# Row maxima of two heads in one VectorE operation over two adjacent PSUM banks

## The edit

The two banks of the score products become one tensor of two banks. The products of heads 2p and 2p + 1 are issued together, and one reduction takes both heads (two in the causal layer, each over both heads). Its semaphore counts pairs: the products of a pair wait until the whole pair before it has been reduced. The places of the products and of the maxima in the lists of both engines move with it. The work around them keeps its own order. The two operands of the reduction, `row` and `max_pair`, are views of the same values as before.

```diff
--- before.py
+++ after.py
@@ -233,7 +233,8 @@
     turn = bank("turn")
     work = [bank("work0"), bank("work1")]
     attended = bank("attended")
-    max_scores = [bank("max_scores0"), bank("max_scores1")]
+    max_pair = ctx.enter_context(nc.psum_tensor("max_pair", [P, 2, 512], F32))
+    max_scores = [max_pair[:, i, :] for i in range(2)]
     prob_scores = [bank("prob_scores0"), bank("prob_scores1")]
     hid_banks = [[max_scores[0], max_scores[1], work[1]], [prob_scores[0], prob_scores[1], attended]]
 
@@ -820,18 +821,18 @@
                         last = dve.tensor_copy(kT[b][r][own, 0:3, :], src[own])
                 last.then_inc(qkT_dve, 1)
 
-            def maxima(m, b, hd):
-                dve.wait_ge(max_mm, count(l, HEADS, m, hd + 1))
-                scores = max_scores[hd % 2]
+            def maxima(m, b, pair):
+                dve.wait_ge(max_mm, count(l, HEADS, m, 2 * pair + 2))
+                row = row_max[b][:, :, 2 * pair:2 * pair + 2].rearrange("p t r -> p r t")
                 if l < DEPTH:
-                    dve.tensor_reduce(row_max[b][:, :, hd], scores[:, 0:2 * WIDE].rearrange("p (t k) -> p t k", t=2),
+                    dve.tensor_reduce(row, max_pair[:, :, 0:2 * WIDE].rearrange("p r (t k) -> p r t k", t=2),
                                       AX.X, ALU.max).then_inc(max_done, 1)
                 else:
-                    dve.tensor_reduce(row_max[b][:, 0:1, hd], scores[:, 0:P], AX.X, ALU.max)
-                    dve.tensor_reduce(row_max[b][:, 1:2, hd], scores[:, P:P + N], AX.X, ALU.max).then_inc(max_done, 1)
+                    dve.tensor_reduce(row[:, :, 0], max_pair[:, :, 0:P], AX.X, ALU.max)
+                    dve.tensor_reduce(row[:, :, 1], max_pair[:, :, P:P + N], AX.X, ALU.max).then_inc(max_done, 1)
 
             def set_max(m, b):
-                dve.wait_ge(max_done, count(l, HEADS, m, HEADS))
+                dve.wait_ge(max_done, count(l, HEADS // 2, m, HEADS // 2))
                 row = q_stack[b][:, :, :, MAXROW]
                 dve.scalar_tensor_tensor(row, row_max[b][:, :, :], -1 / SS, row, ALU.mult, ALU.add).then_inc(max_set, 1)
 
@@ -864,33 +865,27 @@
                     norm_apply(x_stage, x_image, b)
                 if has_next:
                     turned(next_one, 1 - b, 1)
-                    maxima(next_one, 1 - b, 0)
                 if has_x:
                     x_out(x_stage, x_image, b)
                 if has_next:
-                    maxima(next_one, 1 - b, 1)
-                    maxima(next_one, 1 - b, 2)
+                    maxima(next_one, 1 - b, 0)
                     v_low(next_one, 1 - b)
                 if has_done:
                     o_out(done)
                 if has_next:
-                    maxima(next_one, 1 - b, 3)
-                    maxima(next_one, 1 - b, 4)
-                    maxima(next_one, 1 - b, 5)
+                    maxima(next_one, 1 - b, 1)
+                    maxima(next_one, 1 - b, 2)
                 if has_done:
                     residual(done)
                 if has_ahead:
                     qk_low(ahead, b, 0)
                 if has_next:
-                    maxima(next_one, 1 - b, 6)
-                    maxima(next_one, 1 - b, 7)
-                    maxima(next_one, 1 - b, 8)
-                    maxima(next_one, 1 - b, 9)
+                    maxima(next_one, 1 - b, 3)
                 if has_ahead:
                     qk_low(ahead, b, 1)
                 if has_next:
-                    maxima(next_one, 1 - b, 10)
-                    maxima(next_one, 1 - b, 11)
+                    maxima(next_one, 1 - b, 4)
+                    maxima(next_one, 1 - b, 5)
                     set_max(next_one, 1 - b)
                     q2_out(next_one, 1 - b)
 
@@ -1111,7 +1106,7 @@
                 if hd == 0:
                     pe.wait_ge(qkT_dve, count(l, 2, m, 2))
                     pe.wait_ge(qkT_act, count(l, 2, m, 2))
-                need(pe, max_done, count(l, HEADS, m, hd - 1))
+                need(pe, max_done, count(l, HEADS // 2, m, hd // 2))
                 dst = max_scores[hd % 2]
                 r, j = hd % 2, hd // 2
                 if l == DEPTH:
@@ -1122,6 +1117,10 @@
                                      start=(l < DEPTH), stop=True, skip_group_check=(l == DEPTH))
                     at += n
                 last.then_inc(max_mm, 1)
+
+            def max_products(m, b, pair):
+                max_product(m, b, 2 * pair)
+                max_product(m, b, 2 * pair + 1)
 
             def q2_turn(m, b):
 
@@ -1221,70 +1220,57 @@
                     attend(n, b, 0)
                 if has_next:
                     values(next_one, 1 - b)
-                    max_product(next_one, 1 - b, 0)
+                    max_products(next_one, 1 - b, 0)
                 if has_current:
                     prob_product(n, b, 4)
                 if has_x:
                     x_turn(ahead, b)
                 if has_current:
                     attend(n, b, 1)
-                if has_next:
-                    max_product(next_one, 1 - b, 1)
-                if has_current:
                     attend(n, b, 2)
-                if has_next:
-                    max_product(next_one, 1 - b, 2)
-                if has_current:
                     attend(n, b, 3)
                     prob_product(n, b, 5)
                 if has_done:
                     o_turn(done, 1 - b)
+                if has_next:
+                    max_products(next_one, 1 - b, 1)
                 if has_current:
                     prob_product(n, b, 6)
                 if last:
                     following["ahead"](6)
-                if has_next:
-                    max_product(next_one, 1 - b, 3)
                 if has_current:
                     attend(n, b, 4)
                 if has_ahead:
                     qk(ahead, b, 0)
                 if has_next:
-                    max_product(next_one, 1 - b, 4)
-                    max_product(next_one, 1 - b, 5)
+                    max_products(next_one, 1 - b, 2)
                 if has_current:
                     prob_product(n, b, 7)
                 if has_done:
                     project(done)
                 if has_current:
                     attend(n, b, 5)
-                if has_next:
-                    max_product(next_one, 1 - b, 6)
-                if has_current:
                     prob_product(n, b, 8)
                 if has_next:
-                    max_product(next_one, 1 - b, 7)
+                    max_products(next_one, 1 - b, 3)
                 if has_current:
                     prob_product(n, b, 9)
                 if last:
                     following["ahead"](9)
                 if has_ahead:
                     qk(ahead, b, 1)
+                if has_current:
+                    attend(n, b, 6)
                 if has_next:
-                    max_product(next_one, 1 - b, 8)
-                    max_product(next_one, 1 - b, 9)
-                if has_current:
-                    attend(n, b, 6)
+                    max_products(next_one, 1 - b, 4)
+                if has_current:
                     attend(n, b, 7)
+                    prob_product(n, b, 10)
+                    attend(n, b, 8)
+                    prob_product(n, b, 11)
                 if has_next:
-                    max_product(next_one, 1 - b, 10)
-                if has_current:
-                    prob_product(n, b, 10)
-                if has_next:
-                    max_product(next_one, 1 - b, 11)
-                if has_current:
-                    prob_product(n, b, 11)
-                    attend(n, b, 8)
+                    max_products(next_one, 1 - b, 5)
+                if has_current:
                     attend(n, b, 9)
                 if has_next:
                     q2_turn(next_one, 1 - b)
```

## What the kernel has to compute

```python
for l in range(2):
    xn = _ln(h, ln1_w[l], ln1_b[l])
    q, k, v = split_heads(xn @ qkv_w[l].T)
    attn = jnp.einsum('bhnd,bhmd->bhnm', q, k) * (scale * temp[l])
    attn = jnp.where(local_mask, attn, -1e9)
    attn = jax.nn.softmax(attn, axis=-1)              # the row maxima are for this
    h = h + merge(attn @ v) @ proj_w[l].T + proj_b[l]
    h = h + gelu(_ln(h, ...) @ fc1_w[l].T + fc1_b[l]) @ fc2_w[l].T + fc2_b[l]
...
# then the same with a causal mask (w_in, w_out), and the last feed-forward
w = jnp.einsum('bhqd,bhkd->bhqk', q, k)
w = jax.nn.softmax(w * band + NEG * (1.0 - band), axis=-1)
```

## Baseline

| | |
|---|---|
| time, median of 3 (lowest, highest) | 1591.27 us (1586.65, 1599.75) |
| the profiled execution's own time, its span | 1588.09 us, 1586.3 us |
| busy: PE, PE weight load, VectorE (DVE) | 1267.3, 1042.7, 1153.5 us |
| busy: ScalarE (ACT), GpSimd (POOL) | 891.9, 887.7 us |
| instructions: PE, DVE, ACT, POOL | 17076, 2720, 1881, 1077 |
| row maxima, local layers (L827) | 384 operations, 185.1 us busy, 50.4 idle before them |
| transposes of the stacks (L1092), PE idle before them | 92.9 us, most of it, 52.5, until DVE q_stack L836 |

### Its profile

One profiled execution on the slowest core, in us unless ns is written; L12 is line 12 of the kernel. 1 busy time (PEld: TensorE's weight loads), 2 busy tenths in 40 slices (PEclk: granted clock), 3 DMA queues, 4 the chain that ended last, 5 costly groups with the idle time before them and its releaser, 6 DMA issues. The chain is left out here.

```text
span 1586.3 us, 46619 instructions
## 1 busy us (share of the span) xinstructions
PE 1267.3 (80%) x17076; PEld 1042.7 (66%) x17076; DVE 1153.5 (73%) x2720; ACT 891.9 (56%) x1881; POOL 887.7 (56%) x1077
## 2 busy tenths in 40 slices
PE   5787888888889988888888799988888898437560
PEld 3565766667778866777777688867777777324340
DVE  4546788888667757888888467667777777588795
ACT  2435777777622227777777322257777777227642
POOL 4243666666666726666667667546666666420033
PEclk9889999999999979999999899999999999655555
DMA  6430000000000000000000000000000000100002
GB/s 214 150 124 1 2 0 0 0 0 1 2 2 0 0 0 2 1 0 0 0 0 2 1 0 0 1 1 2 0 0 0 0 0 2 51 0 1 0 0 76
DMA packets 12865, 25.28 MB, mean 16 GB/s; under 512 B 1612, under 2 KB 9550, under 8 KB 12789
## 3 DMA queue, kind: packets, MB, share of 16 engines
q1 hardware_dynamic: 12788, 24.24, 4.8%
HBM read 21.23 MB, written 3.01 MB: 15 GB/s over the span
## 5 line engine op out<-in xcount | busy, mean ns | idle before, releaser
L457 POOL TENSOR_TENSOR prob_parts<-probs,prob_parts 128x352 f16<-128x352 f32 x384 | 322.5, 855 | 133.2 <-ACT prob_parts L592 133.1
L589 ACT ACTIVATE probs<-prob_scores 128x352 f32<-128x352 f32 (+1 forms) x576 | 278.0, 483 | 147.8 <-PE prob_scores L1148 144.8
L1172 PE MATMUL attended<-v,prob_parts 128*128 128x17 f16 x6336 | 232.8, 171 | 7.7 <-POOL prob_parts L457 3.2
L1172 PEld LDWEIGHTS attended<-v,prob_parts 128*128 128x128 f16 x6336 | 212.5, 96 | 22.1 <-POOL prob_parts L457 11.9
L460 POOL TENSOR_TENSOR prob_parts<-probs,prob_parts 128x384 f16<-128x384 f32 x192 | 174.6, 923 | 84.7 <-ACT prob_parts L595 84.7
L827 DVE TENSOR_REDUCE row_max<-max_scores 128x2 f32<-128x352 f32 x384 | 185.1, 517 | 50.4 <-PE max_scores L1121 49.9
L1148 PE MATMUL prob_scores<-qT,kT 128*128 128x176 f16 (+2 forms) x1152 | 184.5, 243 | 10.0 <-ACT prob_parts L592 7.0
L592 ACT ACTIVATE prob_parts<-prob_scores 128x352 f16<-128x352 f32 x384 | 183.5, 478 | 0.0
L1121 PE MATMUL max_scores<-kT,qT 128*128 128x176 f16 (+2 forms) x1152 | 177.9, 243 | 7.0 <-DVE row_max L827 4.0
L1044 PE MATMUL work<-qkv_w,xT 96*128 96x192 f16 (+3 forms) x1152 | 169.1, 290 | 8.5 <-ACT qT L572 2.7
L1092 PE MATMUL work<-ident,q_stack 128*128 128x128 f16 x1152 | 91.1, 224 | 92.9 <-DVE q_stack L836 52.5
(11 more groups left out here) (222 smaller groups left out, 2768.7 us busy)
## 6 DMA issues: line engine op xcount, KB each, us to landing
pixels<-in_pixels SPq DMA_DIRECT2D x8, 768.0 KB, 5.3
hid<-in_pixels SPq DMA_DIRECT2D x8, 768.0 KB, 6.0
raw<-in_fc_w SPq DMA_DIRECT2D x4, 576.0 KB
kT<-in_key_rows SPq DMA_DIRECT2D x4, 384.0 KB
out<-yT SPq DMA_DIRECT2D x16, 96.0 KB
out<-yT SPq DMA_DIRECT2D x16, 87.8 KB
raw<-in_qkv_w SPq DMA_DIRECT2D x2, 432.0 KB
raw<-in_patch_w SPq DMA_DIRECT2D x1, 576.0 KB
```

Of the source, the lines that this page charges most:

```text
L457: pool.tensor_tensor(local_view(lo), probs[hd % PB][:, 0:2 * WIDE].rearrange("p (a c) -> p a c", a=2), local_view(hi), ALU.subtract).then_ ...
L589: act.activation(probs[hd % PB][:, 0:width], scores[:, 0:width], ACT.Exp, scale=1 / SS).then_inc(exp_done, 1)
L1172: last = pe.matmul(out[:, t, hd, :], lhsT=pr[:, x, col:col + P], rhs=v[b][:, w, kt, hd, :], start=first_part, stop=True, skip_group_check= ...
```

## Forecast, written ahead of the run

It took the step's end, a chain between VectorE and TensorE, as the bound: tail +1.5 us, subtraction perhaps 0.3 sooner, some tenths on top, taken as +1.4 us times 47 steps, +66 us: 1657 us, 1605 to 1692 for 8 in 10.

## Timing with the edit

The edit cost 4.6% of the run time.

| | before | changed |
|---|---|---|
| time, median (lowest, highest) | 1595.51 us (1586.65, 1599.76), 4 runs | 1669.17 us (1663.11, 1672.66), 4 runs |
| ratio to the kernel before, 95% interval | | 1.0465, 1.0403 to 1.0527 |
| profiled execution's span | 1586.3 us | 1661.3 us |
| busy PE, DVE | 1267.3, 1153.5 us | 1300.4, 1102.7 us |

The account below looks back on a forecast made before the run.

Parts of the forecast that it names:

- What bounds the step: Attention step's end: a VectorE-TensorE chain of last score products, maxima, row write and transposes; heads 8 and 9 now reduced behind L801.
- The removed work: VectorE reductions: six starts fewer a step, pairs 875 ns against 2 x 515, causal 1.07 us against 1.36; 58 us, little on path.
- The tail of +1.5 us: From the second subtraction (L801) to the transposes: reducing and multiplying the last pairs in turn puts the transposes 1.5 us later.
- 0.88 for a reduction: VectorE at the step's end: pair 4 and pair 5 each take 0.88 us to reduce.
- two heads' products: TensorE at the step's end: products of heads 10 and 11, one behind the other, take 0.5 us.
- the two wake-ups: Hand-overs between VectorE and TensorE around pair 5's products: about 0.1 us to wake TensorE, 0.1 back.
- the write of the maxima row: After the last reduction, the row taking the maxima into the query stack costs 0.80 us, as before the change.
- The earlier end of the subtraction: L801 may end 0.3 us sooner, as only one operation and not four stands before it.
- The sum: Whole kernel: +1.4 us a step, times 47 steps, gives +66 us, in all 1657 us.
- The way to the other side: VectorE's order paces the whole step, half its 58 us returns, tail hides: 1562 us; chance of over 1% faster 0.09.

## Review

### Why the prediction was right, and on which terms it was not

**The main cause.** The kernel became 4.65% slower mainly because the change moved work at the end of each step, so that TensorE waits there longer for the last maxima and its clock falls afterwards. Releasing the two banks only in pairs makes this worse, and the shared operation by itself saves time. Four facts show it. With pairs and the pair wait kept, and only the end of the two engines' lists put back (pair 4 reduced ahead of the second q and k subtraction, its products ahead of attends 6 and 7, pair 5's ahead of the last probability product and attends 8 and 9), the kernel took 1615.2 us, 54 us below the changed kernel's 1669.2. The first of these moves alone gave 1641.5. With each head reduced and released apart but the lists left as changed it took 1639.6, and 1638.2 with VectorE's order restored too; putting back the end of TensorE's list in that kernel gave 1607.5. So the coupling by pairs costs 8 us where the order is good (1615.2 against 1607.5, not cleanly apart, and with a row write that happens to be 0.5 us shorter in the kernel with pairs) and some 30 where it is bad (1669.2 against 1639.6).

**What bounds the step: right.** It said that the step's end is a chain between VectorE and TensorE, and that heads 8 and 9 would now be reduced behind the subtraction with the products of 10 and 11 waiting for that. The trace shows this order. TensorE's idle time charged to the pair's reduction rose from 4.0 to 37.1 us in all.

**The removed work: right, and of little use as said.** It put a pair at 875 ns and a causal pair at 1.07 us; they took 884 ns and 416 + 658 ns. VectorE's busy time fell by 51 us (58 were forecast, from durations that partly overlap in the trace). Splitting the operation again, with everything else as changed, gave 1680.2 us: the saving bought about 11 us.

**The tail of +1.5 us: too large, the failing step.** Most terms held: 0.88 for a reduction, 0.48 for two heads' products (0.5 said), 0.06 and 0.04 for the two wake-ups (0.1 each said). But the write of the maxima row was carried over at 0.80 us and took 0.27, so the tail behind the subtraction grew by 0.86 us (1.83 to 2.69) and not by 1.5. That the write would still take 0.80 us was the step that failed: it lasts that long only where it meets a GpSimd subtraction (see the last section), and the later write met none. The earlier end of the subtraction (0.3 said) was 0.12: from the start of the q and k product to it, 2.72 us against 2.84. As a mean the tail grew by 0.89 us in the local layers (1.80 to 2.69) and by 1.26 in the causal one (1.87 to 3.13).

**The clock: missing.** The prediction held TensorE's speed fixed. In the step read, TensorE idled 0.85 and 1.08 us with two heads' products and one attend between, and in the 2 us behind that the granted clock was 0.51 (1.00 before), so the first score product came 0.74 us later after the transposes. As a mean it came 0.60, 0.78 and 0.16 us later in the three layers; in the causal layer the clock fell in 7 of 15 steps only. Eight useless products in that idle time brought the clock back (0.99 in layer 1 against 0.92) and the time to 1647.8 us, 21 us less; in the kernel with heads apart and VectorE's order restored they brought 18. They left the tail at 2.69 us and took the stretch behind the transposes from 7.55 and 7.76 us to 6.98 and 6.91 in the local layers, where the kernel before has 6.95 and 6.98, so there this stretch had grown through the clock. The Trainium skill, page "TensorE: Matmul & The Clock Gate", section "A second HAM failure mode: psum-queue depth-cycling", tells of a kernel that cycles through PSUM banks, where TensorE idles shortly between groups of matmuls often enough that the clock swings between its two levels. The trace agrees: neither of the two waits of the step read is longer than 1.1 us, and the clock fell to its lower level in 12 and 13 of the 15 steps of the two local layers.

**The sum.** It forecast +1.4 us for 47 steps, +66 us, 1657. Layer 1 shows +1.64 a step (18.77 to 20.41) and the three layers, from the first to the last row write, +68 us (866 to 934); the other 7 us lie outside. The total was right because two errors cancelled, which is luck: as means over the three layers the tail grew by 1.0 us where 1.5 was forecast, and the clock took 0.5 us where nothing was; the rest of the step changed by less than 0.1.

**The way to the other side** (VectorE's order sets the pace, 1562 us) did not come: with 51 us of its work gone, VectorE's waits for score products remained (50 us before, 41 after, in the local layers).

**What stays open.** Putting back the end of TensorE's list, with heads apart, undoes several things at once: attend 6 no longer holds up VectorE by 0.31 us, TensorE's wait ahead of the transposes is 1.15 us and not 1.79, and attend 8 is again behind the last probability product, where it had stood before the change. No run parts these. The traces say where the gain of 31 us lies: of 0.68 us a step, 0.35 behind the transposes, where the clock counts, 0.18 ahead of the subtraction's end and 0.15 in the tail, most of that a shorter row write (0.91 to 0.80 us in the local layers). And 14 us remain with heads apart and the end restored (1607.5 against 1593.2), where only the moved products of heads 0 to 7 and the later maxima of heads 0 and 2 are left. They do not lie in the tail, which is the same to 0.01 us (1.80, 1.80 and 1.87); in the local layers 0.2 us a step lie behind the transposes, with the clock at 0.97 and not 0.99, and 0.1 ahead of the subtraction's end, in the causal layer 0.3 there. That part was not tried alone.

### What to carry to other kernels

When two buffers are fused so that one operation can drain both, they become one buffer: look first at where the chain of the step ends, and put what the last product waits for ahead of anything that VectorE does for a later image. Spread TensorE's free work behind its last urgent product, not before it; work that it has already done cannot cover the wait, and here the longer idle time also cost clock afterwards. If a wait must stay, a handful of useless matmuls in it can pay: here 8 of them were worth 21 and 18 us of 1669 and 1638, and 10 us of 1642 with intervals that overlap.

### What the runs showed of the hardware

- One VectorE reduction reads across two adjacent PSUM banks at the same rate: 128, 245, 256, 352, 490 and 704 elements took 279, 400, 416, 515, 658 and 884 ns, all within 12 ns of 147 + 1.03 ns an element.
- The row write (128x24, its two inputs `row_max` and `q_stack` both in SBUF) has no fixed duration. It took 0.27 us where GpSimd was idle. Where it started while GpSimd ran one of its 0.83 us subtractions, it ended 0.12 us after that one: at 304.51 in the kernel that reduces pair 4 ahead of the second subtraction, with GpSimd's two subtractions ending at 304.39. In the kernel before, GpSimd's two began at 308.29, so the first ended near 309.12, and the write ended at 309.25. With pairs kept and the end of the lists restored it started at 317.02, shortly before the end of the first of GpSimd's two (316.28 + 1.71/2 = 317.14), and took 0.27 us all the same. The write's busy time over the kernel fell from 33.1 to 14.0 us by the change, as it was held up in 42 of 48 steps before and in 3 after. The Trainium skill, page "SBUF — State Buffer", section "SBUF: two separate sides", says that a VectorE operation with two SBUF inputs and a GpSimd operation that reads SBUF contend for one port pair, an exclusive lock that the one that starts first keeps for its whole instruction; by that rule the write waits until GpSimd's operation is over, and the traces agree, with 0.27 us and up to 0.92 us for the same instruction.
- TensorE's granted clock fell to its lower level in 13 of the 15 steps of layer 1 where TensorE's waits at the step's end were 0.85 and 1.08 us, in 11 where they were 0.5 and 0.82 us (heads apart, lists as changed), and in 11 and 12 with one wait of 1.55 or 1.79 us. With one wait of 1.14 us it fell in 1 step of the kernel before, and in 5 steps of the kernel with heads apart and the end of the lists restored, so the length of the wait alone does not tell it. With one wait of 0.62 us it fell in 2.
